# One QR step takes SPREAD, P' and four identity matmuls; skew entries go one a step; the skew bias is read from PSUM

## Chip, cores and metric

One core of a Trainium2 chip runs the kernel. The metric is the device time of one execution in microseconds (us). The kernel before takes 497.56 us, the median of 3 runs (497.14 to 498.47).

## What is computed

Inputs are x (2 x 1024 x 288), a conditioning vector for each of the 2 batches, and weights. The first part rotates x in a 64-dimensional subspace; the second is a transformer block with adaptive normalisation. Cut to what matters:

```python
U, _ = qr(P)                                # P: 288 x 64
v = silu(cond) @ W.T + b                    # 2016 entries for each batch
A = zeros(2, 64, 64); A[:, iu, ju] = v; A[:, ju, iu] = -v
R = expm(A)
z = x @ U
x = x + (z @ R - z) @ U.T
ada = silu(c) @ ada_w + ada_b               # six shifts, scales and gates
x = x + gate_msa * attention(modulate(layernorm(x)))      # 16 heads of 18
x = x + gate_mlp * mlp(modulate(layernorm(x)))            # exact gelu, 1152 wide
```

## The kernel before

The program is written for each engine by hand, with semaphores. It has a QR stage (up to about 126 us), then the rotation of x, attention, the projection and the MLP. The change touches the QR stage alone.

**The QR loop.** 64 dependent steps (k = 0 to 63), in each of which TensorE spreads a pivot row with small matmuls (L552, L556, L562, L564: 64 rows, 64 columns of weights, 65 columns streamed, f32, two passes each), VectorE makes the reciprocal of the pivot (L1141), a coefficient (L1143) and the update of the state (L1146), and ScalarE a scaled row (L920, L923). Step k+1 on TensorE waits for L1146 of step k. Two half matrices are worked on at once, the lower one two steps behind (LAG).

**What else rides in the steps.** Every engine has one instruction stream, so other work is placed between the steps by hand, by step number:

- `work` and `pieces`: the filler list of TensorE. "P'" is six small matmuls that transpose P (L474, two of 128 streamed columns and one of 32 for each of two halves); (i, 0) to (i, 2) are transposes of four tiles of x each, on chunk i (L499); (i, 3) is z for chunks i and i+2 (L508, twelve pieces of two matmuls); "ada 0" is four pieces of four matmuls with 288 columns (L490); "mod" is three transposes. `piece_at` gives the step of each piece: from step 7 two a step, from step 45 one. ScalarE copies each finished item out one step later (L884).
- SPREAD (L577): silu(cond) spread over 128 partitions, three matmuls for each batch, two a step in steps 4, 5 and 6.
- Skew entries: 32 VectorE instructions (L1105) that multiply W with SPREAD and sum over the row. `skew_now` puts two into each of steps 8 to 15 and one into each of 16 to 31. At step V_END = 32 VectorE adds the bias (L1157): one tensor_tensor of VR and BR, both in SBUF, which raises v_all.
- v_all lets SyncE write the entries to DRAM (L347) and then gather the rows of the skew matrix with 32 transfers (L354), and ScalarE copy z out (L912). At step EXP_AT = 43, behind the fillers, TensorE waits for all gathers and builds the skew matrix (L524 to L529). From step 45 on the loop also holds the steps of the matrix exponential (L543, L1118 to L1127).
- SyncE issues the loads in this order: P, cond, W of the skew entries (WL, L321), four chunks of x (L325), the skew bias (BR, L326), then the weights. GpSimd scales and splits the weights meanwhile (L421 to L438).

After step 64 come the last four matmuls of the basis and the rotation (L588 to L605).

The lines that set the order around the change:

```python
        piece_at, k, room = [], 7, 2
        for _ in pieces:
            piece_at.append(k)
            room -= 1
            if not room:
                k, room = k + 1, 2 if k + 1 < EXP_AT + 2 else 1
```

Of the kernel before, what the change touches and what calls it, by code (L numbers as in the profile page):

```python
# [8 lines left out]
ALU = mybir.AluOpType  # L9
# [3 lines left out]
B, T, D = 2, 1024, 288  # L13
# [3 lines left out]
P = 128  # L17
# [4 lines left out]
BLK = ((0, 128), (128, 128), (256, 32))  # L22
NF = MLP // P
NSKEW = R * (R - 1) // 2
WTILES = 16
WROWS = NSKEW // WTILES
# [5 lines left out]
def build(nc, x, c, pmat, wskew, bskew, qkv_w, qkv_b, proj_w, proj_b, fc1_w, fc1_b, fc2_w, fc2_b, ada_w, ada_b, out):  # L32
    with ExitStack() as ctx:
# [40 lines left out]
        ident = sb("ident", [P, P])  # L74
# [6 lines left out]
        def part(rows, *dims):  # L81
# [8 lines left out]
            if len(dims) == 3:  # L90
# [3 lines left out]
        VR = part(WROWS, 2, B, WTILES)  # L94
        BR = part(WROWS, WTILES)
# [77 lines left out]
        silu = sem("silu")  # L173
# [40 lines left out]
        MISC = bank[7]  # L214
        TWOP, BELOW, IIP, ROTP = MISC[R:P, 0:R], MISC[:, 2 * R:3 * R + 2], bank[2][:, 0:2 * R], bank[5]
        UPPER, LOWER = slice(0, R), slice(R, P)

        work = ["P'", (0, 0), (0, 1), (0, 2), (2, 0), (2, 1), (2, 2), (1, 0), (1, 1), (1, 2), (3, 0), (3, 1), (3, 2),  # L220
                (0, 3), "ada 0", (1, 3), "mod"]
        ADA_ROWS = ((0, 1, 3, 4), (2, 5))
        FG = len(work)
        work.append("ada 1")
# [6 lines left out]
        ROWS_AT = 4  # L231
        LAG = 2
        EXP_AT = 43
        piece_at, k, room = [], 7, 2
        for _ in pieces:
            piece_at.append(k)
            room -= 1
            if not room:
                k, room = k + 1, 2 if k + 1 < EXP_AT + 2 else 1

        def skew_now(k):

            n = B * (k - 8) if k < 16 else 16 + k - 16
            return range(n, min(n + (2 if k < 16 else 1), B * WTILES)) if k >= 8 else range(0)

        V_END = 32
        NEXP = 3 + SQUARINGS
        LAST = max(piece_at[-1] + 3, EXP_AT + NEXP + 3, R + 1)
        assert sum(len(skew_now(k)) for k in range(V_END)) == B * WTILES


        TURN1_AT = 4
# [62 lines left out]
        def _(sp):  # L315
# [2 lines left out]
            sp.wait_ge(ct_clear, 1)  # L318
            for b, (r0, n) in enumerate(BLK):
                sp.dma_start(CT[0:n, b, :], c[:, r0:r0 + n].rearrange("b p -> p b"), allow_slow_non_contiguous=True).then_inc(in_c, 16)  # L320
            sp.dma_start(WL, wskew.rearrange("(p t) n -> p t n", p=WROWS)).then_inc(in_w, 16)  # L321

            for i in (0, 2, 1, 3):
                b, a = divmod(TPC * i, 8)
                sp.dma_start(X[:, TPC * i:TPC * i + TPC, :], x[b].rearrange("(p a) d -> p a d", a=8)[:, a:a + TPC, :]).then_inc(in_x[i], 16)  # L325
            sp.dma_start(BR, bskew.rearrange("(p t) -> p t", p=WROWS)).then_inc(in_br, 16)  # L326

            def staged(w, bias, dst, s_):
                sp.dma_start(dst[:, 0:2, :], w[0:2 * P, :].rearrange("(b p) n -> p b n", p=P)).then_inc(s_, 16)
# [127 lines left out]
        def _(pe):  # L457
# [88 lines left out]
            for k in range(LAST):  # L546
                j = k - LAG
                out = PIV[k % 2][LOWER, 0:R + 1]
                if 2 <= k <= R:
                    pe.wait_ge(row_ready, k - 1)  # L550
                if 0 <= j < R - 1:
                    pe.matmul(out, ident[LOWER, R + j:R + j + 1].broadcast_to([R, R]), ROWS[LOWER, j % 4, :], start=True, stop=False)  # L552
                if k < R:

                    pe.wait_ge(new, k + 2)
                    pe.matmul(PIV[k % 2][UPPER, 0:R + 1], ident[UPPER, k:k + 1].broadcast_to([R, R]), GA[UPPER, k:R + k + 1],  # L556
                              start=True, stop=True).then_inc(piv_row, 1)
                if 0 <= j < R - 1:
                    if k == LAG:
                        pe.wait_ge(consts, 2)  # L560
                    pe.wait_ge(new, k + 2)
                    pe.matmul(out, NEGI[LOWER, j:j + 1].broadcast_to([R, R]), GA[LOWER, k:R + k + 1], start=False, stop=False)  # L562
                    pe.wait_ge(a_sign, j + 1)
                    pe.matmul(out, SG[LOWER, j:j + 1].broadcast_to([R, R]), GA[LOWER, k:R + k + 1],  # L564
                              start=False, stop=True).then_inc(a_row, 1)
                if 0 <= k - EXP_AT - 2 < NEXP:
                    exp_step(k - EXP_AT - 2)
                for i, (n, p_) in enumerate(pieces):
                    if piece_at[i] == k:
                        filler(n, p_)  # L570
                if k == ROWS_AT:
                    pe.wait_ge(silu, 1)
                for i in range(2 * (k - ROWS_AT), 2 * (k - ROWS_AT) + 2):
                    if 0 <= i < 6:
                        b, kb = divmod(i, 3)
                        r0, n = BLK[kb]
                        mm = pe.matmul(SPREAD[b][:, r0:r0 + n], SC32[0:n, kb, b:b + 1].broadcast_to([n, P]), ident[0:n, 0:n],  # L577
                                       start=True, stop=True)
                        if kb == 2:
                            mm.then_inc(row_psum, 1)  # L580
                if k == EXP_AT:
                    skew_matrix()

# [497 lines left out]
        def _(dve):  # L1081
# [51 lines left out]
            for k in range(LAST):  # L1133
# [19 lines left out]
                skew_entries(k)  # L1153
                if k == V_END:
                    dve.wait_ge(v_sum, B * WTILES)
                    dve.wait_ge(in_br, 16)
                    dve.tensor_tensor(VR[:, 1], VR[:, 0], BR.unsqueeze(1).broadcast_to([WROWS, B, WTILES]), ALU.add).then_inc(v_all, 1)  # L1157
                if -1 <= k - EXP_AT - 2 < NEXP:
                    exp_out(k - EXP_AT - 2)
                if k == R - 1:  # L1160
# [246 lines left out]
```

## Time and profile before

| | before |
|---|---|
| runs | 497.14, 497.56, 498.47 us |
| the profiled execution | 497.95 us, its span 496.1 us |
| mean granted TensorE clock, as recorded | 0.955 |
| busy, share of the span | PE 433.6 us (87%), DVE 280.6 (57%), ACT 233.1 (47%), POOL 89.0 (18%) |
| HBM | 11.37 MB read, 2.38 MB written |

Engines: PE is TensorE's matmuls, PEld its weight loads, DVE VectorE, ACT ScalarE, POOL GpSimd, SP SyncE. A row names line, engine, operation, and the tiles as out<-in. Times are from the start of the span. A matmul in f32 stands as two instructions (passes), a transpose as one. A busy matmul is not one at its peak: matmuls overlap, and their ends are modelled. PEclk is the share of the full TensorE clock of 2.4 GHz that the records show as granted.

### The profile page before, as it was taken

What the parts mean: (1) busy time and instruction counts of PE and PEld (TensorE: products, weight loads), DVE (VectorE), ACT (ScalarE), POOL (GpSimd) and SP (SyncE); (2) the same over time, 40 slices, a digit from 0 to 9 for tenths busy, and PEclk for the clock granted to TensorE, in tenths of its full rate; (3) what the DMA queues carried; (4) which work ended last, traced back from release to release, by engine and by line L of the source; (5) the groups of instructions that cost most, each with busy time, mean ns of one, the idle gap of its engine ahead of it and who ended that gap; (6) DMA issues with size and microseconds to landing.
All of it is one profiled execution on the core that took longest, in us unless ns stands there. A gap on an engine that the chain in (4) does not pass through costs nothing.

```text
span 496.1 us, 11092 instructions
## 1 busy us (share of the span) xinstructions
PE 433.6 (87%) x4501; PEld 289.3 (58%) x4501; DVE 280.6 (57%) x787; ACT 233.1 (47%) x479; POOL 89.0 (18%) x108
## 2 busy tenths in 40 slices
PE   5999979998958999899977788778759999999997
PEld 3766655777345666566645565556524456475675
DVE  3598753567466555666746622136887873735522
ACT  3245423242034888687776787842246520602100
POOL 5079999810000000000000000003510000000000
PEclk9999999999997999899979888889969999999999
DMA  6993000000000000000000000000000001000011
GB/s 182 325 311 103 1 4 1 2 2 1 1 0 1 1 1 3 1 3 3 1 5 5 3 4 1 3 1 2 1 1 0 1 12 37 1 24 25 13 48 38
DMA packets 7783, 14.53 MB, mean 29 GB/s; under 512 B 2540, under 2 KB 6097, under 8 KB 7606
## 3 DMA queue, kind: packets, MB, share of 16 engines
q1 hardware_dynamic: 7732, 13.82, 9.1%
q8 instruction: 36, 0.59, 0.5%
q14 instruction: 15, 0.12, 0.1%
HBM read 11.37 MB, written 2.38 MB: 28 GB/s over the span
## 4 chain that ended last, share of the span: by engine, by line
PE 66%; DVE 15%; ACT 11%; issue 7%; DMA 0%; SPq 0%; DVEq 0%; ACTq 0%
PE psum L852 12%; PE psum L870 11%; PE psum L712 6%; PE psum L552 3%; PE psum L784 3%; PE psum L508 3%; PE psum L556 3%; ACT scratch L965 2%; PE psum L637 2%; PE psum L564 2%; DVE MX L1240 2%; PE psum L698 2%; PE psum L798 2%; PE psum L499 2%; ACT big L997 2%
## 5 line engine op out<-in xcount | busy, mean ns | idle before, releaser
L852 PE MATMUL psum<-scratch,W 128*128 128x512 f16 (+1 forms) x252 | 58.2, 392 | 2.3 <-DVE scratch L1235 2.3
L454 POOL TENSOR_TENSOR X<-X,big 128x288 f32<-128x288 f32 x16 | 12.5, 791 | 249.6 <-DVE big L1339 248.4
L870 PE MATMUL psum<-W,big 128*128 128x288 f16 x432 | 55.7, 286 | 0.0
L712 PE MATMUL psum<-WQ,scratch 128*128 128x288 f16 (+1 forms) x336 | 51.1, 296 | 5.2 <-DVE scratch L1246 5.2
L870 PEld LDWEIGHTS psum<-W,big 128*128 128x128 f16 x432 | 41.0, 98 | 13.7 <-issue 3.8
L1075 ACT ACTIVATE big<-psum 128x512 f32<-128x512 f32 x36 | 21.6, 599 | 57.9 <-PE psum L852 56.9
L1240 DVE TENSOR_REDUCE MX<-psum 128x8 f32<-128x1024 f32 x32 | 39.1, 1221 | 14.8 <-PE psum L662 14.2
L852 PEld LDWEIGHTS psum<-scratch,W 128*128 128x128 f16 (+1 forms) x252 | 25.2, 100 | 33.4 <-issue 3.6
L965 ACT ACTIVATE scratch<-psum,MOD 128x512 f32<-128x512 f32 (+3 forms) x48 | 33.6, 774 | 21.2 <-PE psum L637 7.8
L712 PEld LDWEIGHTS psum<-WQ,scratch 128*128 128x128 f16 (+1 forms) x336 | 31.1, 101 | 17.5 <-issue 6.4
L1019 ACT ACTIVATE big<-psum 128x1024 f32<-128x1024 f32 x32 | 33.2, 1036 | 16.1 <-PE psum L747 15.8
L556 PE MATMUL psum<-scratch,ident 64*64 64x65 f32 x128 | 30.4, 339 | 7.9 <-DVE scratch L1146 7.7
L997 ACT CAST big<-psum 128x512 f16<-128x512 f32 x64 | 34.4, 594 | 0.1
L920 ACT ACTIVATE scratch<-scratch 64x1 f32<-64x1 f32 x63 | 12.8, 203 | 44.4 <-DVE scratch L1141 43.8
L784 PE MATMUL psum<-big,scratch 128*32 128x128 f32 x512 | 23.2, 305 | 10.0 <-ACT scratch L1036 9.4
L923 ACT ACTIVATE scratch<-psum,scratch 64x65 f32<-64x65 f32 x63 | 19.5, 309 | 26.3 <-DVE scratch L1146 26.1
L1374 DVE TENSOR_TENSOR big<-psum,GATE 128x288 f32<-128x288 f32 x16 | 7.3, 458 | 40.8 <-PE psum L870 40.8
L1235 DVE TENSOR_TENSOR scratch<-scratch 128x512 f16<-128x512 f32 (+1 forms) x24 | 16.5, 688 | 24.5 <-ACT scratch L965 24.5
L1141 DVE RECIPROCAL scratch<-psum 128x1 f32<-128x1 f32 (+1 forms) x65 | 10.9, 168 | 33.4 <-PE psum L564 32.3
L552 PE MATMUL psum<-scratch,ident 64*64 64x65 f32 x126 | 29.4, 334 | 0.0
L562 PE MATMUL psum<-scratch 64*64 64x65 f32 x126 | 28.6, 328 | 0.2 <-DVE scratch L1146 0.2
L552 PEld LDWEIGHTS psum<-scratch,ident 64*64 64x64 f32 x126 | 18.5, 206 | 17.0 <-issue 15.0
(200 smaller groups left out, 834.5 us busy)
## 6 DMA issues: line engine op xcount, KB each, us to landing
X<-in_x_dram SPq DMA_DIRECT2D x4, 576.0 KB, 15.0
out_dram<-big SPq DMA_DIRECT2D x16, 144.0 KB, 1.7
big<-in_L_cond_W_dram SPq DMA_DIRECT2D x1, 2268.0 KB
big<-in_L_cond_ada_w_dram SPq DMA_DIRECT2D x2, 864.0 KB, 16.4
stage<-in_L_cond_fc_w_dram SPq DMA_DIRECT2D x1, 1296.0 KB
big<-in_L_cond_fc_w_dram SPq DMA_DIRECT2D x1, 1152.0 KB
stage<-in_L_cond_qkv_w_dram SPq DMA_DIRECT2D x1, 864.0 KB
big<-in_L_cond_fc_w_dram SPq DMA_DIRECT2D x3, 144.0 KB
```

What stands on the lines that cost most here:

```text
L552: pe.matmul(out, ident[LOWER, R + j:R + j + 1].broadcast_to([R, R]), ROWS[LOWER, j % 4, :], start=True, stop=False)
L556: pe.matmul(PIV[k % 2][UPPER, 0:R + 1], ident[UPPER, k:k + 1].broadcast_to([R, R]), GA[UPPER, k:R + k + 1], start=True, stop=True).then_in ...
L562: pe.matmul(out, NEGI[LOWER, j:j + 1].broadcast_to([R, R]), GA[LOWER, k:R + k + 1], start=False, stop=False)
L712: mm = pe.matmul(UB[gu % 2][:, 0:D], HT[0:r, n % 2, a_, P * a:P * a + P], WQ[0:r, w_, D * w:D * w + D], start=(p_ == 0), stop=(p_ == 6))
L784: mm = pe.matmul(PO[c_][32 * g:32 * g + 32, P * q:P * q + P], VG[:, w % 2, c_, 4 * q + g, :], E[:, s_ % 2, c_, P * g:P * g + P], start=Tru ...
L852: mm = pe.matmul(FB[idx % 3], W1[0:r, w_, P * m:P * m + P], HT[0:r, n % 2, a_, :], start=(p_ == 0), stop=(p_ == 6))
L870: mm = pe.matmul(YB[t % 2][:, 0:D], g[:, a_, f, cols], W2[:, w_, f, :], start=False, stop=(f == NF - 1 and w_ == 1))
L965: act.activation(dst, src, ACT.Identity, scale=MOD[0:rows, 2 * l + 1, b, batch:batch + 1], bias=MOD[0:rows, 2 * l, b, batch:batch + 1]).th ...
L997: act.copy(columns(QKT[pr // 4][:, w, :], 16 * (pr % 4), q), src.rearrange("p (h v m) -> p h v m", h=4, v=16)).then_inc(col_done, 1)
L1019: act.activation(E[:, s_ % 2, :, :], psum[:, 3:5, :] if s_ > 16 and s_ % 2 else psum[:, 0:2, :], ACT.Exp, scale=DH ** -0.5 / (QSCALE * QSC ...
L1075: act.activation(G32[:, idx % 2, :], FB[idx % 3], ACT.Gelu, scale=1.0 / (FINE * FINE)).then_inc(gelu_sb, 1)
L1240: dve.tensor_reduce(MX[:, n, :].rearrange("p (c g) -> p c g", c=2)[:, :, 4 * u:4 * u + 4], psum[:, 3:5, :].rearrange("p a (g c) -> p a g c ...
```

## The change

Six parts. In step 4 TensorE now issues all six SPREAD matmuls, a copy of the skew bias into PSUM by a matmul with the identity (BRP), four 128x128 matmuls of the identity with itself into an unused filler bank, and all six pieces of P'. The other pieces start at step 6, two a step, and from step 32 on one a step. "ada 0" goes ahead of (0, 3). Skew entries go one a step in steps 5 to 36; V_END becomes 36. The bias add reads BRP from PSUM in place of BR from SBUF, and TensorE, not VectorE, waits for the bias to arrive. SyncE loads the bias ahead of WL.

```diff
+        BRP = SPREAD[1][0:WROWS, D:D + WTILES]
...
-                (0, 3), "ada 0", (1, 3), "mod"]
+                "ada 0", (0, 3), (1, 3), "mod"]
...
-        piece_at, k, room = [], 7, 2
-        for _ in pieces:
+        BURST = 6
+        WARM = 4
+        piece_at, k, room = [ROWS_AT] * BURST, ROWS_AT + 2, 2
+        for _ in pieces[BURST:]:
             piece_at.append(k)
             room -= 1
             if not room:
-                k, room = k + 1, 2 if k + 1 < EXP_AT + 2 else 1
+                k, room = k + 1, 2 if k + 1 < 32 else 1
 
         def skew_now(k):
 
-            n = B * (k - 8) if k < 16 else 16 + k - 16
-            return range(n, min(n + (2 if k < 16 else 1), B * WTILES)) if k >= 8 else range(0)
-
-        V_END = 32
+            return range(k - ROWS_AT - 1, k - ROWS_AT) if 0 <= k - ROWS_AT - 1 < B * WTILES else range(0)
+
+        V_END = ROWS_AT + B * WTILES
...
+            sp.dma_start(BR, bskew.rearrange("(p t) -> p t", p=WROWS)).then_inc(in_br, 16)
             sp.dma_start(WL, wskew.rearrange("(p t) n -> p t n", p=WROWS)).then_inc(in_w, 16)
...
-            sp.dma_start(BR, bskew.rearrange("(p t) -> p t", p=WROWS)).then_inc(in_br, 16)
...
+                if k == ROWS_AT:
+                    pe.wait_ge(silu, 1)
+                    for b in range(B):
+                        for kb, (r0, n) in enumerate(BLK):
+                            mm = pe.matmul(SPREAD[b][:, r0:r0 + n], SC32[0:n, kb, b:b + 1].broadcast_to([n, P]), ident[0:n, 0:n],
+                                           start=True, stop=True)
+                        if b == 1:
+                            pe.wait_ge(in_br, 16)
+                            mm = pe.matmul(BRP, ident[0:WROWS, 0:WROWS], BR, start=True, stop=True)
+                        mm.then_inc(row_psum, 1)
+                    for _ in range(WARM):
+                        pe.matmul(FILL[1][:, 0:P], ident[:, :], ident[:, :], start=True, stop=True)
                 for i, (n, p_) in enumerate(pieces):
                     if piece_at[i] == k:
                         filler(n, p_)
-                if k == ROWS_AT:
-                    pe.wait_ge(silu, 1)
-                for i in range(2 * (k - ROWS_AT), 2 * (k - ROWS_AT) + 2):
-                    if 0 <= i < 6:
...
                 if k == V_END:
                     dve.wait_ge(v_sum, B * WTILES)
-                    dve.wait_ge(in_br, 16)
-                    dve.tensor_tensor(VR[:, 1], VR[:, 0], BR.unsqueeze(1).broadcast_to([WROWS, B, WTILES]), ALU.add).then_inc(v_all, 1)
+                    dve.tensor_tensor(VR[:, 1], VR[:, 0], BRP.unsqueeze(1).broadcast_to([WROWS, B, WTILES]), ALU.add).then_inc(v_all, 1)
```

## Rows read from the trace of the kernel before

**Rows 1.** The page: the chain that ended last, by engine.

```profile
PE 66%; DVE 15%; ACT 11%; issue 7%; DMA 0%; SPq 0%; DVEq 0%; ACTq 0%
```

**Rows 2.** Windows: stretch, length; PE, PEld, DVE, ACT, POOL busy (count); clock; DMA share, GB/s.

```profile
80.00:90.00 10.00, 10.00 (x88) 5.88 (x82) 3.12 (x15) 2.93 (x11) 9.85 (x4) 1.00 0.01 2
140.00:144.00 4.00, 3.94 (x18) 3.82 (x19) 1.63 (x5) 1.57 (x3) 0.00 (x0) 1.00 0.00 0
144.00:147.40 3.40, 2.11 (x12) 1.40 (x11) 1.72 (x4) 2.65 (x4) 0.00 (x0) 1.00 0.00 0
147.40:154.30 6.90, 3.03 (x13) 1.96 (x14) 6.07 (x21) 0.86 (x2) 0.00 (x0) 0.51 0.00 0
```

**Rows 3.** Groups of 140-144 and of 144.4-146.4 us: count, busy us, mean ns, idle.

```profile
L637 PE MATMUL psum<-order,scratch 128*128 128x128 f32 x16 | 3.8, 431 | 3.1 <-DVE scratch L1219 3.1
...
L637 PE MATMUL psum<-order,scratch 128*96 128x128 f32 x5 | 0.7, 273 | 0.0
```

**Rows 4.** Timeline of VectorE: start, us; L1146 of steps 4,5,16,17,32,33,34,40,42,44,45,54.

```profile
12.67 0.28 DVE L1146 SCALAR_TENSOR_TENSOR scratch<-psum,scratch 128x64 f32<-128x64 f32 x1
14.66 0.28 DVE L1146 SCALAR_TENSOR_TENSOR scratch<-psum,scratch 128x64 f32<-128x64 f32 x1
...
21.30 0.46 DVE L1105 CUSTOM_DVE_ANT_0 big<-big,psum 126x288 f32<-126x288 f32 x1
...
34.67 0.28 DVE L1146 SCALAR_TENSOR_TENSOR scratch<-psum,scratch 128x64 f32<-128x64 f32 x1
...
36.27 0.28 DVE L1146 SCALAR_TENSOR_TENSOR scratch<-psum,scratch 128x64 f32<-128x64 f32 x1
...
60.63 0.28 DVE L1146 SCALAR_TENSOR_TENSOR scratch<-psum,scratch 128x64 f32<-128x64 f32 x1
...
65.44 0.28 DVE L1146 SCALAR_TENSOR_TENSOR scratch<-psum,scratch 128x64 f32<-128x64 f32 x1
...
67.04 0.28 DVE L1146 SCALAR_TENSOR_TENSOR scratch<-psum,scratch 128x64 f32<-128x64 f32 x1
...
79.15 0.28 DVE L1146 SCALAR_TENSOR_TENSOR scratch<-psum,scratch 128x64 f32<-128x64 f32 x1
...
84.98 0.28 DVE L1146 SCALAR_TENSOR_TENSOR scratch<-psum,scratch 128x64 f32<-128x64 f32 x1
...
89.74 0.28 DVE L1146 SCALAR_TENSOR_TENSOR scratch<-psum,scratch 128x64 f32<-128x64 f32 x1
91.83 0.28 DVE L1146 SCALAR_TENSOR_TENSOR scratch<-psum,scratch 128x64 f32<-128x64 f32 x1
...
108.25 0.29 DVE L1146 SCALAR_TENSOR_TENSOR scratch<-psum,scratch 128x64 f32<-128x64 f32 x1
```

**Rows 5.** Timeline of TensorE: blocks of SPREAD and of P', drain included.

```profile
12.04 1.22 PE L577 MATMUL psum<-ident,scratch 128*128 128x128 f32 x4
...
14.03 1.35 PE L577 MATMUL psum<-ident,scratch 32*128 32x32 f32 x4
...
18.28 1.11 PE L474 MATMUL psum<-ident,scratch 128*64 128x128 f32 x4
```

**Rows 6.** Timeline: the bias add, and GpSimd's work beside it.

```profile
60.37 4.54 POOL L425 TENSOR_TENSOR W<-big,W 128x2304 f16<-128x2304 f32 x1
...
61.14 3.82 DVE L1157 TENSOR_TENSOR scratch<-scratch 126x32 f32<-126x32 f32 x1
```

**Rows 7.** SyncE's issues (start, us), the first L525, and X's landing (page, part 6).

```profile
7.24 0.43 SPq L326 DMA_DIRECT2D scratch<-in_L_cond_b_dram  x1
...
64.99 0.33 SPq L347 DMA_DIRECT2D skew_entries<-scratch  x1
66.51 9.86 SPq L354 DMA_DIRECT2D scratch<-skew_entries  x32
...
87.49 0.80 PE L525 MATMUL psum<-scratch,ident 128*128 128x128 f32 x2
...
X<-in_x_dram SPq DMA_DIRECT2D x4, 576.0 KB, 15.0
```

More of the change, by code:

```diff
@@ L238, in build @@
             if not room:
-                k, room = k + 1, 2 if k + 1 < EXP_AT + 2 else 1
+                k, room = k + 1, 2 if k + 1 < 32 else 1
         def skew_now(k):
-            n = B * (k - 8) if k < 16 else 16 + k - 16
-            return range(n, min(n + (2 if k < 16 else 1), B * WTILES)) if k >= 8 else range(0)
-        V_END = 32
+            return range(k - ROWS_AT - 1, k - ROWS_AT) if 0 <= k - ROWS_AT - 1 < B * WTILES else range(0)
+        V_END = ROWS_AT + B * WTILES
         NEXP = 3 + SQUARINGS
         LAST = max(piece_at[-1] + 3, EXP_AT + NEXP + 3, R + 1)
-        assert sum(len(skew_now(k)) for k in range(V_END)) == B * WTILES
+        assert sum(len(skew_now(k)) for k in range(V_END + 1)) == B * WTILES
+        assert all(piece_at[last_piece[work.index((i, 3))]] >= V_END for i in range(2))
         TURN1_AT = 4
@@ L570, in _ @@
                         filler(n, p_)
-                if k == ROWS_AT:
-                    pe.wait_ge(silu, 1)
-                for i in range(2 * (k - ROWS_AT), 2 * (k - ROWS_AT) + 2):
-                    if 0 <= i < 6:
[L575 to L580, printed above, removed]
                 if k == EXP_AT:
```

## The prediction

> **What bounds the kernel now.** I read the chain of work first [rows 1]: two thirds of it is TensorE, but it passes through stages with different limits, so only the stage of the change counts. That is the QR: 64 dependent steps, each one TensorE (the four small matmuls of L552 to L564), then VectorE (L1141, L1143, L1146). The start of L1146 in each step is the clock hand, because everything of the next step waits for it. Step 16 starts it at 34.67 and step 17 at 36.27: the undisturbed step is 1.60 us, although it carries two transposes and one skew entry [rows 4]. Every longer step has a price tag. From L1146 of step 4 (12.67) to that of step 54 (108.25) the stage is 95.6 us long [rows 4], of which 50 x 1.60 = 80 us is the plain chain; the rest is what fillers and waits add. Only that rest, and the 1.60 itself, can change.
>
> **The clock comes next,** since a dense stretch of matmuls bears on it. The column PEclk reads 1.00 up to 147 us, but the matmuls say otherwise: the same 128x128 f32 pass has a mean of 431 ns at 140 to 144 us and 273 ns (96 output rows, 128 columns streamed as before) just after 144.4 [rows 3]; the block of SPREAD at 12.04, four such passes, lasts 1.22 us, and so belongs with the 431 ns [rows 5]. In 140 to 144, 18 passes fill 3.94 us, 219 ns each [rows 2]. So TensorE runs at 1.2 GHz, the lower level, up to 144 us, and at 2.4 GHz after; I take the 1.00 before that as "no record". What it did before it rose: four microseconds of full 128x128 matmuls with nothing between. It had been "busy 10.00 of 10" at 80 to 90 us too, with 64-row and 64-column work, and had stayed at the lower level. It fell again at 147.4, after a stretch with 12 passes in 3.4 us, and read 0.51 until 154.3 [rows 2].
>
> **The change part by part** (all at 1.2 GHz; steps by the starts of L1146).
>
> Step 4 gets everything at once. SPREAD's six matmuls ran in steps 4 to 6 in blocks of 1.22, 1.35 and 1.35 us (the first two are shown), some 0.25 us of each being the drain of the last pass: 3.2 us joined. P' ran in three blocks like the 1.11 us shown: 2.6 us joined. The four identity matmuls are 8 passes of 219 ns, 1.75 us. BRP is two passes of 16 columns behind a change of weights; no row has that form, it lies between 0.2 us (one full pass) and 0.6 us (what the short matmul makes of the second block: 1.35 less the 0.8 of one long matmul); I take the upper end, since its weights are as wide. With 0.15 us for a seam the PE part of step 4 is 8.3 us in place of 1.0 us [rows 5]. Before, 1.0 us already made the step 1.99 [rows 4], so the excess goes straight onto the chain: **+7.3 us**. Nothing covers it: the next pivot row is queued behind it on TensorE, VectorE waits for that, ScalarE for VectorE.
>
> Steps 5 to 15 lose their fillers of SPREAD and P' and the second skew entry (two entries of 0.46 us fill VectorE; one hides behind TensorE, as step 16 shows). They took 34.67 - 14.66 = 20.0 us for 11 steps; at 1.60 they take 17.6: **-2.4 us**. The transposes, moved four steps up, still find X: its transfers, issued from 4 to 7 us, land 15.0 us later in the median [rows 7], and step 6 comes at about 23.6 us. The first entry moves from step 8 to step 5, but step 5 is now at 22 us and the entry ran at 21.30 before [rows 4], so the weights are there. BR goes ahead of WL on SyncE's queue, which costs every transfer behind it 0.43 us [rows 7] and none its date; BR itself is asked for at about 15 us.
>
> The bias add (L1157): 126x32 elements in 3.82 us, where L1146 with 128x64 needs 0.28. It ends within 0.1 us of GpSimd's 4.54 us tensor_tensor that started at 60.37 [rows 6]. Both its inputs are in SBUF; L1146 and L1105 have one in PSUM and never stretch beside GpSimd. With the bias in PSUM the add should cost 0.2 us and hide: step 32 goes from 4.81 to 1.60, **-3.2 us**.
>
> Steps 34 to 39 carry two (i,3) pieces each and take 79.15 - 67.04 = 12.1 us; now one piece a step, which fits beside VectorE: 9.6, **-2.5 us**. "ada 0" (steps 40, 41: 5.83 us, 2.6 over) moves to steps 30 and 31 at the same price: **0**.
>
> Steps 42 to 44 take 6.85 us now. Here a wait is added: v_all moves from step 32 to step 36, but skew_matrix stays in step 43. Behind v_all SyncE writes the entries out, waits, and issues 32 gathers one after the other: from 64.99 to 76.37, 11.4 us, and the last must still land (about 1 us, by the 1.5 us between the write's issue and the first gather's) [rows 7]. v_all ends 1.25 us after L1146 of step 36 (0.5 as from 60.63 to 61.14, a skew entry 0.5, the add 0.2), so TensorE can start skew_matrix 13.7 us after it, while step 43 comes 7 x 1.60 = 11.2 us after it. TensorE is in order: step 44's pivot row is queued behind. From L525's start to L1146 of step 44 it took 89.74 - 87.49 = 2.25 us; so step 43 takes 13.7 + 2.25 - 11.2 = 4.7 us (2.87 before), and with 1.6 and 1.75 for its neighbours the three take 8.05: **+1.2 us**.
>
> Steps 45 on: the exponential's matmuls and a piece together overrun the step. 45 to 53 take 16.4 us, 2.0 over 9 x 1.60, for six (1,3) pieces and "mod"; with eleven pieces in 45 to 55 it is 3.5: **+1.5 us** (0 to 2 by how many of them hide: one did).
>
> Sum: +7.3 - 2.4 - 3.2 - 2.5 + 0 + 1.2 + 1.5 = **+1.9 us**. The profiled execution took 497.95 us, 0.4 above the median of 497.56; against the median that is 499.5.
>
> **The clock's part.** Does the stretch lift TensorE to 2.4 GHz, and does it stay? For it: the stretch has four full-array matmuls in a row behind SPREAD's. Against: the rise at 144 came after twice as many full passes without a gap; here 8 full passes stand between two blocks of half width or less [rows 2, 5]. And step 5 behind it has four quarter-array matmuls and no filler: less work than the stretch of 144 to 147.4 after which the clock fell. So I hold it likeliest that the level stays 1.2 GHz or rises for a few steps only.
> The page "TensorE: Matmul & The Clock Gate" of the Trainium skill (Part 1) says that sustained activity releases the throttle and that an idle stretch brings it back; by it an 8 us stretch would lift the clock and the QR, whose TensorE gaps are below 1 us, would hold it. The row of 80 to 90 us, wholly busy and yet at 1.2 GHz, speaks against that rule for narrow matmuls.
>
> **The rivals.**
> A, faster: the clock rises in step 4 and holds. A 128-column pass loses 0.15 us (431 to 273 ns), a 65-column one about half; the chain of a step has three in series, about 0.22 us less: 1.38 us a step. Held while two transposes go with each step (to 31): 27 x 0.22 = 5.9, "ada 0" half its excess, 1.3, the tail of the stretch 0.5: 7.7 less, +1.9 - 7.7 gives 491.8. Held to step 64: 32 x 0.22 = 7 more and 2 of the exponential's excess: about 483. For it: everything that VectorE has in a step (one entry) fits 1.38. Against: above. It decides when half-width work and quarter-array steps count as activity. Chance 0.25, the two about even.
> B, no measurable change: it rises for a part of P' and some steps, then falls: 1.5 less, 498.0. Chance 0.14.
> C, slower by more: the add still waits for GpSimd although its bias is in PSUM (up to 3 us of the 3.2 stay), or the gathers land later than I have it: 502.5. Point of decision: whether one SBUF input is enough to be held off. L1146 and L1105 say no. Chance 0.11.
> My forecast, 1.2 GHz throughout: 0.50, with 498 to 501 for its own terms (BRP, exponential, gathers).
>
> **How the numbers follow.** 0.3% of the time is 1.5 us, about what a measurement of this kernel can tell from none. Of the forecast's 0.50, 0.31 lies over 499.05, 0.17 within, 0.02 below; C adds 0.11 to slower; of B 0.08 is same and 0.06 faster; A is faster, 0.25. That gives slower 0.42, same 0.25, faster 0.33. The range goes from 489 (A held to step 31, with its own error) to 502; outside are A held to the end, 0.12, and a part of C.
>
> **What the profile after would show.** Forecast right: L1146 of step 5 at about 22 us in place of 14.66; steps 5 to 29 at 1.60; the passes of WARM at 421 to 431 ns; L1157's successor 0.2 us; a wait of TensorE at L528 or L525 of 2 us or more in step 43; the first clock record still near 146 us. Wrong: passes of 270 ns and steps below 1.5 us behind step 4, or no wait before skew_matrix, or a bias add of microseconds.

## The result and the profile after

The changed kernel takes 500.0 us (median of 5 runs, 499.61 to 500.1); the kernel before took 497.14 beside it (5 runs, 496.98 to 498.47). The ratio is 1.0065, with an interval of 1.0041 to 1.0089: slower by 0.65%. The profiled execution took 499.97 us with a span of 498.1, against 497.95 and 496.1 before. So the two traces explain 2.0 us; the medians are 2.9 apart, by the interval 2.0 to 4.4.

The page: the span, the busy times by engine, and the chain that ended last.

```profile
span 498.1 us, 11111 instructions
PE 436.7 (88%) x4511; PEld 292.1 (59%) x4511; DVE 277.8 (56%) x787; ACT 233.1 (47%) x479; POOL 89.0 (18%) x108
PE 67%; DVE 13%; ACT 11%; issue 6%; SPq 2%; DMA 1%; DVEq 0%; ACTq 0%
```

Against [rows 1] VectorE loses 2 points of the chain and SyncE's queue and the DMA gain 3: a first sign that the bias add has left and the gathers of the skew entries have come in.

The timeline of VectorE: start and length in us, then the instruction. L1151 is the L1146 of before, the hand that I read the steps by; these are steps 4, 5, (the first skew entry), 16, 32, 33, 34, 40, 42, 43, 44, 45 and 59.

```profile
12.93 0.28 DVE L1151 SCALAR_TENSOR_TENSOR scratch<-psum,scratch 128x64 f32<-128x64 f32 x1
...
22.42 0.28 DVE L1151 SCALAR_TENSOR_TENSOR scratch<-psum,scratch 128x64 f32<-128x64 f32 x1
...
22.93 0.46 DVE L1110 CUSTOM_DVE_ANT_0 big<-big,psum 126x288 f32<-126x288 f32 x1
...
40.25 0.28 DVE L1151 SCALAR_TENSOR_TENSOR scratch<-psum,scratch 128x64 f32<-128x64 f32 x1
...
68.46 0.28 DVE L1151 SCALAR_TENSOR_TENSOR scratch<-psum,scratch 128x64 f32<-128x64 f32 x1
...
70.06 0.28 DVE L1151 SCALAR_TENSOR_TENSOR scratch<-psum,scratch 128x64 f32<-128x64 f32 x1
...
71.66 0.28 DVE L1151 SCALAR_TENSOR_TENSOR scratch<-psum,scratch 128x64 f32<-128x64 f32 x1
...
81.26 0.28 DVE L1151 SCALAR_TENSOR_TENSOR scratch<-psum,scratch 128x64 f32<-128x64 f32 x1
...
84.46 0.29 DVE L1151 SCALAR_TENSOR_TENSOR scratch<-psum,scratch 128x64 f32<-128x64 f32 x1
...
86.06 0.28 DVE L1151 SCALAR_TENSOR_TENSOR scratch<-psum,scratch 128x64 f32<-128x64 f32 x1
...
90.94 0.28 DVE L1151 SCALAR_TENSOR_TENSOR scratch<-psum,scratch 128x64 f32<-128x64 f32 x1
...
92.54 0.28 DVE L1151 SCALAR_TENSOR_TENSOR scratch<-psum,scratch 128x64 f32<-128x64 f32 x1
...
118.41 0.28 DVE L1151 SCALAR_TENSOR_TENSOR scratch<-psum,scratch 128x64 f32<-128x64 f32 x1
```

Subtract neighbours and compare with [rows 4]. Step 4 is 9.49 us (1.99 before). Steps 5 to 15 take 17.83 (20.01). Step 32 is 1.60 (4.81). Steps 34 to 39 take 9.60 (12.11). Step 43 alone is 4.88 (2.87). By the last step of the QR L1151 stands at 126.33, where L1146 stood at 124.18: +2.2 us, and the work behind the QR takes 371.8 us (371.9 before). The whole difference lies in the QR.

The timeline of TensorE through the dense stretch, the drain of the last pass included in each block, and then in step 43; in brackets the idle time before an instruction and what ended it.

```profile
12.30 3.50 PE L575 MATMUL psum<-ident,scratch 128*128 128x128 f32 x12
...
15.73 0.61 PE L579 MATMUL psum<-scratch,ident 126*126 126x16 f32 x2
...
16.18 2.06 PE L582 MATMUL psum<-ident 128*128 128x128 f32 x8
...
18.16 2.86 PE L477 MATMUL psum<-ident,scratch 128*64 128x128 f32 x12
...
20.95 0.37 PE L555 MATMUL psum<-scratch,ident 64*64 64x65 f32 x1
...
88.72 0.77 PE L528 MATMUL psum<-scratch,ident 128*128 128x128 f32 x2 [2.60 <-DMA scratch<-skew_entries]
```

SPREAD, BRP, the identities and P' stand one behind the other, and the next pivot row (L555) comes only at 20.95: 8.65 us that the chain waits for. The last row shows the new wait, 2.60 us for the gathers. SyncE's queue shows why:

```profile
76.08 0.34 SPq L350 DMA_DIRECT2D skew_entries<-scratch  x1
77.62 9.86 SPq L357 DMA_DIRECT2D scratch<-skew_entries  x32
```

The bias add (L1161) started at 75.87 and lasted 0.19 us, the 32 gathers are issued until 87.48, and TensorE gets its operand 1.24 us later. Before, the same queue work began at 64.99 [rows 7] and was over long before step 43.

The windows: stretch, length; busy us (count) of PE, PEld, DVE, ACT, POOL; granted clock; DMA share, GB/s.

```profile
12.30:20.90 8.60, 8.60 (x35) 7.06 (x34) 0.82 (x4) 0.51 (x2) 0.00 (x0) 1.00 0.99 318
...
143.50:147.50 4.00, 4.00 (x20) 3.86 (x19) 0.70 (x2) 2.90 (x4) 0.00 (x0) 1.00 0.00 0
147.50:150.90 3.40, 1.41 (x6) 0.67 (x4) 2.27 (x5) 1.44 (x2) 0.00 (x0) 1.00 0.00 0
150.90:157.70 6.80, 3.86 (x16) 2.31 (x18) 5.63 (x20) 1.16 (x3) 0.00 (x0) 0.50 0.01 2
```

And the group of the identity matmuls: count, busy us, mean ns of one pass, idle before it.

```profile
L582 PE MATMUL psum<-ident 128*128 128x128 f32 x8 | 2.1, 439 | 0.0
```

The 439 ns belong with the 431 of the lower level, 1.2 GHz, and not with the 273 of the higher [rows 3]. The trace has its first record of the clock at 147.5 us, behind 4 us filled by 20 passes, as at 144.0 before [rows 2]; the 1.00 ahead of it is again "no record". Steps stay at 1.60 us behind the stretch. In this execution 8.6 us without a gap did not give the QR the higher level.

### The profile page after: what moved, and what is told of

Read it like the earlier page. It is cut to its first block, busy times and chain, and to the rows that moved or that the text cites. A ratio compares the mean times of both kernels' runs of the same rounds, so it can differ in the third digit from the quotient of the medians.

```text
span 498.1 us, 11111 instructions
## 1 busy us (share of the span) xinstructions
PE 436.7 (88%) x4511; PEld 292.1 (59%) x4511; DVE 277.8 (56%) x787; ACT 233.1 (47%) x479; POOL 89.0 (18%) x108
## 4 chain that ended last, share of the span: by engine, by line
PE 67%; DVE 13%; ACT 11%; issue 6%; SPq 2%; DMA 1%; DVEq 0%; ACTq 0%
PE psum L875 11%; PE psum L857 10%; PE psum L717 6%; PE psum L555 4%; PE psum L559 3%; PE psum L789 3%; PE psum L502 3%; PE psum L642 3%; PE psum L703 2%; ACT scratch L970 2%; PE psum L567 2%; DVE MX L1244 2%; PE psum L511 2%; PE psum L803 2%; DVE BN L1191 2%
## 5 line engine op out<-in xcount | busy, mean ns | idle before, releaser
L857 PE MATMUL psum<-scratch,W 128*128 128x512 f16 (+1 forms) x252 | 56.8, 385 | 2.3 <-DVE scratch L1239 2.3
L875 PEld LDWEIGHTS psum<-W,big 128*128 128x128 f16 x432 | 41.0, 98 | 13.7 <-issue 3.8
L1146 DVE RECIPROCAL scratch<-psum 128x1 f32<-128x1 f32 (+1 forms) x65 | 10.9, 168 | 37.1 <-PE psum L567 36.0
L555 PE MATMUL psum<-scratch,ident 64*64 64x65 f32 x126 | 29.6, 336 | 0.0
L555 PEld LDWEIGHTS psum<-scratch,ident 64*64 64x64 f32 x126 | 18.3, 204 | 18.8 <-issue 16.8
## 6 DMA issues: line engine op xcount, KB each, us to landing
out_dram<-big SPq DMA_DIRECT2D x16, 144.0 KB, 1.7
big<-in_L_cond_fc_w_dram SPq DMA_DIRECT2D x3, 144.0 KB
```

The source lines that it names most:

```text
L857: mm = pe.matmul(FB[idx % 3], W1[0:r, w_, P * m:P * m + P], HT[0:r, n % 2, a_, :], start=(p_ == 0), stop=(p_ == 6))
L875: mm = pe.matmul(YB[t % 2][:, 0:D], g[:, a_, f, cols], W2[:, w_, f, :], start=False, stop=(f == NF - 1 and w_ == 1))
```

## The experiments

The first question was what each part is worth alone; the second, what would lift TensorE's clock inside the QR and keep it up. In e1 and e3 to e9 the diff is against the kernel after, in e2 against the kernel before. Identity matmuls that are added write columns of PSUM that nobody reads.

One caution on totals. No experiment changes the work behind the QR, yet in the traces it takes from 366.6 us (e6) to 372.1 (e1), and 371.8 in the change. It is shortest in e4, e6 and e8 (369.3, 366.6, 369.1), the three traces whose record lacks the short fall of the clock that all others have between 192 and 222 us. So an effect inside the QR is read from its steps, and a median can differ from them by 2 us and more.

**e1: the dense stretch without the identities.**

```
-        WARM = 4
+        WARM = 0
```

> The changed kernel without its four identity matmuls. Theory on record (TensorE stays at 1.2 GHz in the QR): their 8 passes of 213 ns lie bare on the chain, so step 4 goes from 9.48 to 7.8 us and the time from 500.0 to 498.3 us. Rival (the identities lift the clock for a while and so pay for themselves): no gain, 500 us or more, with some later step longer than in the changed kernel.

Measured: 498.11 us (10 runs, 495.88 to 498.76) beside 496.85 for the kernel before; ratio 1.0013 [0.9992, 1.0034]. Step 4 is 7.59 us instead of 9.49, so the four identities cost 1.9 us and, in the profiled execution of the change, gave nothing back. Without them the change is within the measurement's error of the kernel before. One thing was not expected. The windows of e1, columns as above:

```profile
62.30:65.70 3.40, 3.13 (x46) 1.91 (x44) 2.49 (x11) 1.20 (x5) 3.40 (x2) 1.00 0.00 0
65.70:140.00 74.30, 66.88 (x550) 46.07 (x551) 44.30 (x196) 19.31 (x77) 32.23 (x43) 0.50 0.01 2
```

Here the clock has a record from 62.3 on: it rose there for 3.4 us, at "ada 0" (steps 30 and 31), and fell back for the rest of the QR. Steps 30 to 32 took 2.70, 1.60 and 1.41 us where the change took 2.92, 2.92 and 1.60: 1.7 us less, which is not the identities' doing. The same rise at "ada 0" is in the profile of e2 (78.3 to 81.7 us). Two of the ten executions of e1 have the mean clock of this record (0.876; 496.49 and 496.71 us). The rise is a part of the spread between executions, and a reason to read a cost from its steps and not only from a total.

**e2: only the bias in PSUM**, in the kernel before; the load of the bias goes ahead of WL as in the change, and the add stays in step 32, beside GpSimd's tensor_tensor.

```
+                        if kb == 2 and b == 1:
+                            pe.wait_ge(in_br, 16)
+                            mm = pe.matmul(BRP, ident[0:WROWS, 0:WROWS], BR, start=True, stop=True)
...
-                    dve.wait_ge(in_br, 16)
-                    dve.tensor_tensor(VR[:, 1], VR[:, 0], BR.unsqueeze(1)...
+                    dve.tensor_tensor(VR[:, 1], VR[:, 0], BRP.unsqueeze(1)...
```

> The kernel before with the bias part alone: BR loaded ahead of WL, copied into PSUM by one matmul behind SPREAD in step 6, the add in step 32 reads it there. Theory: the 3.82 us add becomes 0.2 us and step 32 goes from 4.81 to 1.60; the copy adds 0.6 us to step 6: 497.3 - 3.2 + 0.6 = 494.7 us. Rival (the add is held off by GpSimd although one input is in PSUM, or the wait comes back in the next step): 497 us or more.

Measured: 495.12 us (9 runs, 492.06 to 496.38) beside 496.85; ratio 0.9966 [0.9943, 0.999]. The timelines of GpSimd and VectorE in step 32:

```profile
60.90 4.55 POOL L426 TENSOR_TENSOR W<-big,W 128x2304 f16<-128x2304 f32 x1
...
61.74 0.19 DVE L1160 TENSOR_TENSOR scratch<-scratch,psum 126x32 f32<-126x32 f32 x1
```

This is the pair of [rows 6], the same two instructions at the same time, with one input of the add moved to PSUM: 0.19 us for 3.82, in the middle of a 4.55 us tensor_tensor of GpSimd. Step 32 went from 4.81 to 1.60 and step 6, which now carries BRP, from 2.12 to 2.66. By these two steps the part is worth 2.7 us net; the medians give 1.7, by the interval 0.5 to 2.8, and the profiled execution is the fastest of the nine, with the rise at "ada 0" in it. One input in SBUF is not enough to be held off. In the change itself the add also took 0.19 us, but there it stands in step 36, beside a tensor_scalar of GpSimd; only e2 shows it beside the same instruction as before.

**e3: two skew entries a step in steps 5 to 8**, so that the last one comes four steps sooner, and the add and the gathers with it.

```
-            return range(k - ROWS_AT - 1, k - ROWS_AT) if 0 <= k - ROWS_AT - 1 < B * WTILES else range(0)
+            n = k - ROWS_AT - 1 + min(max(k - ROWS_AT - 1, 0), 4)
+            return range(n, min(n + (2 if k <= ROWS_AT + 4 else 1), B * WTILES)) if k > ROWS_AT else range(0)
...
-        V_END = ROWS_AT + B * WTILES
+        V_END = ROWS_AT + B * WTILES - 4
```

> The changed kernel with two skew entries in each of steps 5 to 8, so that the entries end in step 32 as before and not in step 36. Theory (step 43 waits for the 32 gathers behind the late entries): its idle of 2.60 us before the skew matrix goes, step 43 falls from 4.88 to about 2.3 us, four steps grow by 0.11 us: 500.0 - 2.6 + 0.4 = 497.8 us. Rival (the excess of step 43 is the skew matrix's own work, which would be there anyway): 500.0 us or a little more.

Measured: 496.41 us (10 runs, 495.78 to 498.56) beside 496.85; ratio 0.9992 [0.9976, 1.0009]. Steps 43 and 44 by L1152, the hand of this kernel:

```profile
86.08 0.28 DVE L1152 SCALAR_TENSOR_TENSOR scratch<-psum,scratch 128x64 f32<-128x64 f32 x1
...
88.33 0.28 DVE L1152 SCALAR_TENSOR_TENSOR scratch<-psum,scratch 128x64 f32<-128x64 f32 x1
```

Step 43 is 2.25 us and TensorE waits for no gather. So the wait for the gathers was worth 4.88 - 2.25 = 2.6 us. Steps 5 to 8 pay for it with 1.71 us each, 6.85 together, where the change took 6.65: 0.2 us. The QR ended at 123.74, 2.6 us sooner than in the change: 2.4 are these two, and 0.2 lie before step 0. The remaining 1.0 us between the spans (494.5 and 498.1) lies behind the QR.

**e4: sixteen identities in the stretch.**

```
-        WARM = 4
+        WARM = 16
```

> The changed kernel with 16 identity matmuls in step 4 in place of 4, and nothing in the later steps. Theory (wide work is needed to rise and also to hold): the clock rises in step 4 as in e5_hold (11.75 us for the step), falls again within a few steps, and steps are 1.60 us from step 8 on at the latest: 500.0 + 2.3 - 0.5 = 501.8 us. Rival (once up, the QR steps alone hold it, since TensorE never idles 1 us): steps of 1.42 us to the end of the stage or to the wait of step 43: 496 us or less.

Measured: 499.69 us (6 runs, 499.44 to 501.77) beside 496.29; ratio 1.008 [1.0053, 1.0107]. The windows of e4, then the groups of the identity matmuls in 16 to 20.5 and in 21.1 to 23 us:

```profile
12.50:21.00 8.50, 8.50 (x37) 7.92 (x37) 0.66 (x3) 0.51 (x2) 0.00 (x0) 1.00 0.97 304
21.00:27.90 6.90, 5.74 (x53) 4.31 (x51) 3.11 (x15) 1.62 (x6) 0.00 (x0) 1.00 1.03 336
27.90:31.30 3.40, 3.22 (x20) 2.16 (x20) 2.51 (x13) 1.61 (x5) 3.00 (x1) 0.50 1.03 369
```

```profile
L582 PE MATMUL psum<-ident 128*128 128x128 f32 x21 | 4.8, 428 | 0.0
...
L582 PE MATMUL psum<-ident 128*128 128x128 f32 x10 | 1.4, 286 | 0.0
```

Now it rises: at 21.1 us, from 428 to 286 ns a pass, to 2.4 GHz. Steps 5 and 6 take 1.42 us. Then it falls at 27.9, though TensorE was busy 5.74 of the 6.90 us between, and from step 7 on the step is 1.60 again. The twelve more identities cost 2.6 us in step 4 (12.12), and two fast steps give back 0.4: by the trace the QR ends 2.2 us later than in the change (128.49). The median does not show it (499.69 beside 500.0), since the work behind the QR took 2.5 us less in this trace. Twenty-four more full passes lift the clock; keeping it is another matter, and steps with a 64-column chain, P' and two transposes did not. What e4 does not separate is how many full passes there are and how long the stretch is: the rise comes 8.6 us behind its start, and the stretch of the change is over after 8.65.

**e5: sixteen identities, and two in every step behind them.**

```
-        WARM = 4
+        WARM = 16
...
+                if ROWS_AT < k < R:
+                    for _ in range(2):
+                        pe.matmul((EXPM if k < 40 else ROTP)[:, 384:512], ident[:, :], ident[:, :], start=True, stop=True)
```

> The changed kernel with 16 identity matmuls in step 4 in place of 4, and two more identity matmuls in each step from 5 to 63 (into unused PSUM columns). Theory (the level needs wide work both to rise and to hold, and a QR step alone is too narrow): the clock rises within step 4 and stays; a step takes about 1.38 us, 59 x 0.22 = 13 us less, ada 0 and the exponential give back 4 more, the 12 added identities cost 3.5: 500.0 - 13.5 = 486.5 us. Rival (the level does not depend on the width of the work, or does not rise in the QR at all): the added 0.86 us a step overruns the step by some 0.4 us each and the time is 525 us or more.

Measured: 512.48 us (4 runs, 511.56 to 518.39) beside 496.85; ratio 1.033 [1.027, 1.039]. It was to be the fastest so far and is the slowest of all. The windows, and then what TensorE waited for in step 43 (us in total, times, longest):

```profile
20.20:81.00 60.80, 60.75 (x618) 47.83 (x617) 46.41 (x219) 26.27 (x91) 52.42 (x22) 1.00 0.38 112
81.00:85.00 4.00, 0.56 (x6) 0.20 (x5) 0.53 (x3) 0.38 (x2) 3.85 (x3) 1.00 0.01 1
85.00:88.00 3.00, 1.99 (x20) 1.68 (x21) 0.18 (x2) 0.35 (x3) 3.00 (x1) 0.51 0.00 0
90.00:125.00 35.00, 35.00 (x279) 27.48 (x276) 13.31 (x60) 6.15 (x24) 8.97 (x36) 0.50 0.01 2
```

```profile
PE psum L528 <- DMA scratch<-skew_entries: 4.5, 1, 4.5
```

Up to 81 us the theory is right: the higher level for 60.8 us, steps 5 to 29 at 1.42 (step 8 at 1.68), "ada 0" at 2.24 a step. But in step 43 TensorE idles 4.5 us (2.6 in the change), and behind that stretch, 0.56 busy of 4.00, the clock falls (its record turns to 0.50 at 85.1 us). The longer wait is only in part the work of the faster steps, which bring TensorE to it 0.3 us sooner, counted from the hand of step 36. The larger part is on SyncE's queue:

```profile
71.85 0.33 SPq L350 DMA_DIRECT2D skew_entries<-scratch  x1
74.91 9.88 SPq L357 DMA_DIRECT2D scratch<-skew_entries  x32
```

The first gather is issued 3.06 us behind the write of the entries, where the change had 1.54; the traces of e2 and e9 have 3.07 and 2.69, all others 1.5, and why is open. Whether the clock would have outlived a wait 1.5 us shorter was not tried, but all four executions took over 511 us. Behind the fall the step with two identities takes 3.04 us at 1.2 GHz, TensorE busy 35.00 of 35.00: the cover that was free at 2.4 GHz is itself the bound at 1.2. The miss is 26 us against my expectation; e6 shows that nearly all of it hangs on this one wait.

**e6: e5 with the entries of e3**, so that the gathers are there.

```
-        WARM = 4
+        WARM = 16
...
-        V_END = ROWS_AT + B * WTILES
+        V_END = ROWS_AT + B * WTILES - 4
...
+                    for _ in range(2):
+                        pe.matmul((EXPM if k < 40 else ROTP)[:, 384:512], ident[:, :], ident[:, :], start=True, stop=True)
```

> e5_hold with two skew entries in each of steps 5 to 8, so that the gathers land before step 43. Theory (in e5_hold the clock fell because TensorE stood still for the gathers in step 43): no idle of microseconds in step 43, the clock stays up to step 63, steps 9 to 42 take 1.42 to 1.5 us and the last twenty under 1.9: the QR ends 10 us earlier than in the changed kernel, 490 us. Rival (the matmuls of the exponential are too narrow and let it fall anyway): the steps behind 45 go back to about 3.0 us, 515 us.

Measured: 487.93 us (4 runs, 485.77 to 490.44) beside 496.29; ratio 0.9832 [0.9778, 0.9886]. The windows around step 43 and from there on:

```profile
82.00:86.00 4.00, 3.99 (x52) 3.04 (x53) 2.40 (x12) 2.09 (x8) 3.85 (x3) 1.00 0.00 0
86.00:123.00 37.00, 35.48 (x449) 26.58 (x448) 23.99 (x108) 11.56 (x47) 13.88 (x37) 1.00 0.01 2
```

Without the wait the level is held from 20.9 to 123.3 us, and the same two identities a step that made e5 slower by 3.3% make this one faster by 1.7%. The two differ in when the entries end and the gathers start, and by 512.48 - 487.93 = 24.6 us (the ends of the QR, 140.06 and 117.27, by 22.8). Against the kernel before, the QR of this trace ends 6.9 us sooner and the work behind it is 5.3 shorter; two of the four executions took 4 us more than the profiled one, and there is no trace of them.

**e7: the lift where it costs least.** No stretch in step 4: SPREAD and BRP stay there, P' goes back among the fillers. The identities begin while TensorE would wait for P, six in each of steps 0 to 3, two in each step up to 44, then one; entries as in e3; two pieces a step up to step 37.

```
-        BURST = 6
-        WARM = 4
+        BURST = 0
+        WARM = 0
...
-                k, room = k + 1, 2 if k + 1 < 32 else 1
+                k, room = k + 1, 2 if k + 1 < 38 else 1
...
+            pe.wait_ge(pool_step, 4)
+            for _ in range(3):
+                pe.matmul(ROTP[:, 384:512], ident[:, :], ident[:, :], start=True, stop=True)
...
+                if k < R:
+                    for _ in range(6 if k < 4 else 2 if k < EXP_AT + 2 else 1):
+                        pe.matmul((EXPM if k < 40 else ROTP)[:, 384:512], ident[:, :], ident[:, :], start=True, stop=True)
```

> The clock is lifted from the start: three identity matmuls while TensorE waits for P, six in each of steps 0 to 3, two in each step to 44 and one in each to 63 (unused PSUM columns); SPREAD alone in step 4, P' as ordinary pieces from step 6, bias from PSUM, entries as in e6. Theory: the clock is up by step 3, the lift costs 4.6 us of chain in place of 8, 60 steps at 1.42 us: the QR ends at about 109 us in place of 126.3, 483 us, faster than both kernels. Rival (six matmuls a step with the QR's narrow ones between do not lift it, or one a step does not hold it): steps 0 to 3 at 3.4 us and the rest above 1.6 us, 505 us or more.

Measured: 482.53 us (4 runs, 481.38 to 484.5) beside 496.29; ratio 0.9726 [0.9688, 0.9764]: faster than both kernels, by 2.7% against the one before. The windows, and the busy times of the page:

```profile
2.00:11.50 9.50, 9.39 (x42) 8.23 (x43) 1.85 (x9) 2.60 (x7) 5.33 (x24) 1.00 0.75 205
11.50:60.00 48.50, 48.43 (x466) 39.76 (x465) 39.31 (x188) 21.24 (x73) 31.28 (x16) 1.00 0.64 196
60.00:113.00 53.00, 52.28 (x649) 38.06 (x647) 34.31 (x160) 19.63 (x77) 38.96 (x45) 1.00 0.01 2
```

```profile
PE 427.9 (89%) x4759; PEld 296.3 (62%) x4759; DVE 277.0 (58%) x787; ACT 232.0 (48%) x479; POOL 89.2 (19%) x108
```

The first clock record is a rise at 11.5 us, and the next one falls at 113.9. Steps 0 and 1 cost 3.33 and 3.07 us (1.35 and 1.69 in the change) and pay for the lift; from step 9 to 31 the step is 1.42. The last step comes at 111.14, 13.0 us sooner than before. TensorE has 248 more matmuls in its record than in the change and is busy 8.8 us less.

**e8: only the order of the pieces**, two a step again up to step 43.

```
-                k, room = k + 1, 2 if k + 1 < 32 else 1
+                k, room = k + 1, 2 if k + 1 < EXP_AT + 2 else 1
```

> The changed kernel with two pieces a step up to step 44 again, not one from step 32 on. Theory (the slots that one piece a step frees before step 43 are lost in the wait for the gathers, and cost again behind step 45): steps 32 to 42 take 2.0 us in place of 1.60, step 43 falls from 4.88 to 2.9 us because the gathers have landed, steps 45 to 58 lose their 3.4 us of excess: 4.5 - 2.0 - 3.4 is 0.9 us less, 499.1 us. Rival (one piece a step is a gain of 2.5 us by itself, as the price list of the prediction has it, and step 43 keeps its wait): 502 us.

Measured: 498.63 us (10 runs, 495.82 to 499.96) beside 496.48; ratio 1.0027 [1.0001, 1.0052]. With pairs the steps from 32 to 42 are 1.89 or 2.08 us again, 22.1 us for 17.6 in the change. In that time the gathers land, so step 43 is 2.86 with no wait, 2.0 less. Steps 45 to 58, with fewer pieces left, take 22.7 for 25.9. That is +4.5 - 2.0 - 3.1 = -0.6. L1151 of the last step comes at 125.53, 0.8 sooner than in the change, the other 0.2 before step 0. So one piece a step saved 4.5 us of the eleven steps in which it spreads the work, and all of it came back in two other places. One of the two is not its own: the wait in step 43 needs the late entries too. In e3, with one piece a step and early entries, step 5 to the last step take 101.49 us, in e8 103.33. So with the entries early, one piece a step is worth some 2 us (an estimate from these two; pairs with early entries were not run).

**e9: e7 with one identity a step from step 4 on.**

```
-                    for _ in range(6 if k < 4 else 2 if k < EXP_AT + 2 else 1):
+                    for _ in range(6 if k < 4 else 1):
```

(against e7)

> e7_lift_first with one identity matmul a step from step 4 on, not two to step 44. Theory (what holds the level is the amount of wide work in a stretch, narrow work hardly counts): where the pieces are 32 columns wide or absent it falls, and from there on steps take 1.60 us or more to the end of the QR: 490 us or more. Rival (one full matmul a step is enough beside the pieces): the clock stays, the steps 33 to 37 with two (i,3) pieces lose their excess: 480.5 us.

Measured: 497.42, 497.42, 494.42 and 481.76 us, beside 496.48; a ratio of such a set says little. The windows of the profiled execution (497.42):

```profile
10.40:20.60 10.20, 9.97 (x92) 8.57 (x92) 4.30 (x22) 2.33 (x9) 0.00 (x0) 1.00 0.98 286
20.60:78.00 57.40, 57.40 (x348) 42.01 (x347) 37.24 (x175) 21.72 (x69) 48.43 (x22) 0.50 0.40 120
79.00:110.00 31.00, 30.91 (x380) 22.50 (x378) 19.07 (x89) 11.19 (x44) 20.80 (x39) 1.00 0.01 2
```

The groups of the second stretch that are as wide as the array, the identities and the transposes:

```profile
L589 PE MATMUL psum<-ident 128*128 128x128 f32 x56 | 22.0, 497 | 0.0
...
L506 PE MATMUL psum<-ident,X 128*128 128x128 f32 x32 | 10.2, 421 | 0.0
```

The level was up from 10.4, fell at 20.6 once a step had one identity instead of six, stayed at 1.2 GHz for 57 us with TensorE busy in every one of them, and rose again at 78.7, at "ada 0". From there it stayed up to 129.9, behind the end of the QR, still with one identity a step, but with pieces of z and the exponential in place of the transposes. So one identity a step was too little in the first part and enough in the second. The theory as I wrote it, that wide work decides and narrow work hardly counts, does not explain both: of 128x128 passes the first part has 88 in 57.4 us, and the second 28 in the 20 us from 90 to 110. The two parts differ in the transposes, in the narrower pieces and in the level that they started from, and no run here separates these. One of four executions took e7's time and has e7's mean clock in its record (0.936); presumably it held the level, but there is no trace of it. So with one identity a step the outcome of the first part hangs on the execution. With two, none of the eight executions of e6 and e7 (481.38 to 490.44 us) took a time like the three here.

## Why the prediction was right

I forecast +1.9 us and slower, as the likeliest of three outcomes; the traces say +2.0, the medians +2.9, with 1.9 just outside the interval of 2.0 to 4.4. The 0.9 between traces and medians is not in any step, and the work behind the QR differs by more than that between traces. By the steps of the sum:

- **Step 4, +7.3.** Measured +7.5: the block lasts 8.65 us where I had 8.3. From start to start SPREAD took 3.43 (I had 3.2), BRP 0.45 (0.6), the identities 1.98 (1.75), and P' 2.79 up to the next pivot row (2.6). Three terms were some 0.2 short each and BRP with the seam 0.3 too long. For the identities I took 219 ns for a pass from a stretch of another form, and their eight passes took 248 ns each here; for SPREAD and P' I had joined the old blocks. Nothing covered the excess, as e1 shows from the other side: 1.9 us of identities away, 1.9 us off the step.
- **Steps 5 to 15, -2.4.** Measured -2.2; step 8 took 1.85 instead of 1.60: L1148 begins 0.28 us late there, and the profile shows nothing that held it. The transposes found their data.
- **The bias add, -3.2.** Measured -3.2, and e2 shows the cause alone: beside the same work of GpSimd, PSUM in place of one SBUF input. Rival C's point of decision falls.
- **Steps 34 to 39, -2.5.** Measured -2.5. But it was no gain of the change: e8 undoes it and its QR is 0.6 shorter. I had +1.2 and +1.5 further on, and did not draw the conclusion that this edit, with the entries as late as they are, causes the second, shares in the first, and gives nothing.
- **"ada 0", 0.** Two steps of 2.92 in both.
- **Steps 42 to 44, +1.2.** Measured 8.08 for 6.85, +1.2; step 43 is 4.88 (I had 4.7), with 13.86 us from L1151 of step 36 to L528 (13.7). e3 takes the wait away and confirms its size.
- **Steps 45 on, +1.5.** Steps 45 to 58 take 25.87 us; before they took 24.42.
- **Not in the sum:** +0.26 at the start, where TensorE waited 3.7 us for P (3.4 before). In e1 to e4, with the same order of loads, the hand of step 0 starts at 6.46 to 6.55 (6.70 in the change, 6.44 before, 6.64 in e6), so the order of the loads alone does not make it. And -0.37 in step 25, which took 1.97 before and 1.60 here; I had passed over it, and its cause is open.

The measured terms are 7.5 - 2.2 - 3.2 - 2.5 + 0 + 1.2 + 1.5 + 0.3 - 0.4 = +2.2 us for the QR, and the work behind it is 0.15 shorter: +2.0. Each large term is right by itself. That the sum is right within 0.1 is luck, for five misses of 0.15 to 0.4 us cancel.

**The clock.** I gave 0.50 to 1.2 GHz throughout, and the profiled execution shows that. Two of my reasons fit what came: in e4 a stretch with 24 more full passes lifts it, and the steps behind it lose it within 7 us. The third was a misreading, of which below. Rival A's point of decision, whether half-width work and light steps hold the level, is now answered: they did not (e4, and the first part of e9 with one identity a step), and with two whole-array matmuls a step it held (e5 up to its wait, e6, e7 up to step 44). Its price of a step was near: 1.42 us, where it had 1.38.

The row that I called 64-row and 64-column work was misread. In 80 to 90 us [rows 2] TensorE also ran the rest of "ada 0", in column groups of 32, and the skew matrix with two passes of 128x128 (L525, [rows 7]):

```profile
81.44 1.18 PE L490 MATMUL psum<-big,scratch 32*32 32x288 f32 x8
```

"ada 0" is just the work that lifted the clock in other executions, so that row does not show what narrow matmuls do. That a busy TensorE can stay at 1.2 GHz is carried by e9 and e5 instead. Rival B, a short rise, cannot be excluded for every execution. The mean recorded clock was 0.955 in three of the five executions of the change and 0.828 in two, of 500.02 and 499.61 us. A record that begins, as in e4, near 21 us and is then at 0.50 up to 147.5 gives 0.955 - 0.5 x 126 / 498 = 0.83. So in these two the clock may have risen for a moment near the end of the stretch; they stand at most 0.4 us below the median. There is no trace of them. A mean of 0.83 to 0.84 also stands in four of ten executions of e3, five of ten of e8 and in all six of e4, whose trace has the rise at 21.1 us.

The Trainium skill, "TensorE: Matmul & The Clock Gate" (Part 1), says that sustained activity releases the throttle and that idling brings it back. The traces agree for the fall in e5 (0.56 us busy of 4.00) and for the rises in e4 and e7 (8.50 busy of 8.50 and 9.39 of 9.50 ahead of them). They disagree where TensorE was busy all the time and yet stayed down: e9 had 57.40 busy of 57.40 at 0.50 with one identity a step, e5 35.00 of 35.00 with two, and e4 fell after 5.74 busy of 6.90. By that rule the stretch of the change would have lifted and held the clock; the measurement decides against it.

Left open: why two of five executions of the change have another record; why "ada 0" lifts the clock in some executions and not in others; what decides e9; why two identities a step keep the level but did not bring it back for 47.8 us behind the wait of e5; why the write of the entries takes twice as long in some executions; and 0.9 us of the medians. I also did not try the whole of e7 without its bias in PSUM, or one identity a step with the dense stretch kept.

## What to carry to other kernels

A dense stretch on a serial chain is paid in full, and what it buys must be asked for twice: does the clock rise, and does the work behind it keep it up; filler that is free at 2.4 GHz (two whole-array matmuls in a step of 1.42 us) keeps it, and costs more than it gained where one wait lets it fall. Before speeding up a chain, look for what does not speed up with it: here a write and 32 small gathers, 11.4 to 12.9 us on one queue whatever the clock; the wait for them made the difference between -1.7% (e6) and +3.3% (e5). When an edit moves fillers, add its gains and its debts in one line; one piece a step gained 4.5 us in eleven steps and repaid 5.1, of which 2.0 in a wait that earlier entries take away (e3).

## What the runs showed of the hardware

- Being busy is not what keeps TensorE's clock up. At 1.2 GHz it was busy 57.40 of 57.40 us (e9) and 35.00 of 35.00 (e5); at 2.4 GHz it stayed for 102 us with two 128x128 matmuls in a step (e6, from 20.9 to 123.3 us), and as long in e7 (11.5 to 113.9), with one in a step from step 45 on.
- Nor is it the added wide work alone. In e9, with one 128x128 matmul in each step, the level was 1.2 GHz for 58 us (20.6 to 78.7) and 2.4 GHz for 51 us (78.7 to 129.9); in e5, two in each step kept 2.4 GHz to the wait and did not bring it back from 85.1 to 132.9 us.
- "ada 0", matmuls with 32-column weights in four column groups at once, lifted the clock in some executions: for 3.4 us in e1 and e2, to the end of the QR in e9, where an identity a step follows.
- The step of the chain falls from 1.60 to 1.42 us when the clock doubles, 11%: the matmuls in series are a small part of it, and VectorE's instructions keep their durations (0.28 us for the hand in both).
- An add with both inputs in SBUF took 3.82 us beside GpSimd's tensor_tensor and 0.19 with one in PSUM (e2): a factor of 20 for where the second input lies. It ended at 64.96 us, GpSimd's instruction at 64.91 [rows 6].
- Between the issue of a 15.8 KB write to DRAM and that of the first gather, which waits for it, lay 1.5 us in eight traces and 2.7 to 3.1 in three (e2, e5, e9). The 32 gathers took 9.9 us to issue in all.
- The profile's clock column reads 1.00 where there is no record; a mean of 0.955 and one of 0.828 went with the same time.
